# Attention scores on 64-row halves of the array, and both maximum matmuls of a slot moved to its head

## The diff under test

Each head now has a stack of its own rows: the even head of a pair lies on partitions 0 to 51, the odd one on 64 to 115, with its key bias and maximum rows, on the key side and the query side. The zero half of the query side goes. Every score matmul contracts 52 rows that begin at partition 0 or 64, where it was 97 or 100 that began at 0. The rows of ones are written by memsets of whole stacks on VectorE, where two DMA did it. Within a pair, the maximum matmuls take the heads in swapped order, so that they use the other half than the exponent matmuls of their slot. The second maximum matmul moves from the end of the slot to its head: exponent tile 0, maximum matmul, exponent tile 1, maximum matmul, exponent tiles 2 and 3. The general path for other masks is changed alongside and does not run here.

```diff
@@ -51,7 +51,8 @@
 PAIRS = H // 2
 HH = H // 2
 PROWS = 6 * DK
-MASK_ROW = 2 * PROWS
+STRIP = 64
+MASK_ROW = PROWS
 MAX_ROW = MASK_ROW + 1
 SROWS = MAX_ROW + 3
 NSET = 3
@@ -60,6 +61,7 @@
 SCALE = float(DK) ** -0.5
 EPS = 1e-5
 FAR = 1.0e30
+ONES2 = 1.0019378662109375
 SKIP = 1.0e6
 WARM = 36
 CT = [(0, 128), (128, 128), (256, 64)]
...
@@ -145,7 +146,7 @@
         xnT = sb("xnT", [P, S], F32)
         valid = sb("valid", [P, 3, QT], F32)
         KSa = sb("KSa", [P, PAIRS * (SK + 3)], BF16)
-        QS = sb("QS", [P, NSET, PAIRS, 2, S], BF16)
+        QS = sb("QS", [P, NSET, PAIRS, S], BF16)
         VSf = sb("VSf", [P, NSET, 4, H * VCOL], F32)
         probs = sb("probs", [P, 8, 4 * S], F32)
         wmax = sb("wmax", [P, NWIN, QT, H], F32)
...
@@ -429,7 +430,7 @@
                 dst = path.ks(b, i)
                 src = kspread[st].rearrange("(s h d) n k -> h (d n) s k", h=2, d=DK)
                 for hp in range(2):
-                    eng.dma_start(dst[PROWS * hp:PROWS * (hp + 1), :, :], src[hp])\
+                    eng.dma_start(dst[STRIP * hp:STRIP * hp + PROWS, :, :], src[hp])\
                        .then_inc(s_ks[i if path.general else st], 16)
 
             def spread_q(path, b):
@@ -451,16 +452,17 @@
                     wait(eng, s_st, H * (b - NSET + 1))
                 src = qspread[st].rearrange("(s h d) n k -> h (d n) s k", h=2, d=DK)
                 for hp in range(2):
-                    eng.dma_start(QS[PROWS * hp:PROWS * (hp + 1), st, :, hp, :], src[hp]).then_inc(s_qs[st], 16)
+                    eng.dma_start(QS[STRIP * hp:STRIP * hp + PROWS, st, :, :], src[hp]).then_inc(s_qs[st], 16)
 
             def max_rows(path, b, half):
 
                 st, s0 = path.set_of(b), half * PAIRS // 2
                 wait(eng, s_mT, 2 * b + half + 1)
                 for c in range(3):
-                    dst = QS[MAX_ROW + c:MAX_ROW + c + 1, st, s0:s0 + PAIRS // 2, :, :]
-                    eng.dma_start(dst.rearrange("c s h q -> c (s h) q"), mT[HH * c:HH * (c + 1), half, :])\
-                       .then_inc(s_mr, 16)
+                    for hp in range(2):
+                        row, src = STRIP * hp + MAX_ROW + c, HH * c + HH // 2 * hp
+                        eng.dma_start(QS[row:row + 1, st, s0:s0 + PAIRS // 2, :], mT[src:src + HH // 2, half, :])\
+                           .then_inc(s_mr, 16)
 
             def store_x2(b):
                 wait(eng, s_x2, b + 1)
...
@@ -486,15 +483,9 @@
             load_ctx(padded, 1, 0)
             load_x()
 
-            quarter = (SK + 3) // 4
-            quarters = KSa[:, :].rearrange("p (s k) -> p s k", k=quarter)
-            eng.wait_ge(s_rowpat, 2)
-            eng.dma_start(quarters[MAX_ROW:SROWS], ones_row[0:3, 0:quarter].unsqueeze(1)
-                          .broadcast_to([3, 4 * PAIRS, quarter])).then_inc(s_const, 16)
-            eng.wait_ge(s_fill, NSET)
-            q_ones()
             spread_k(padded, 0, 0)
             spread_q(padded, 0)
+            eng.wait_ge(s_fill, 3)
             stack_k(padded, 0, 0)
             stack_q(padded, 0)
             eng.wait_ge(s_flag, 1)
@@ -503,8 +494,9 @@
 
                 every = KSa[:, 0:NSET * PAIRS * KPAD].rearrange("p (s k) -> p s k", k=KPAD)
                 eng.wait_ge(s_kbias, 1)
-                eng.dma_start(every[MASK_ROW:MAX_ROW, :, 0:WKEYS],
-                              keybias[:, :].unsqueeze(1).broadcast_to([1, NSET * PAIRS, WKEYS])).then_inc(s_const, 16)
+                for row in (MASK_ROW, STRIP + MASK_ROW):
+                    eng.dma_start(every[row:row + 1, :, 0:WKEYS],
+                                  keybias[:, :].unsqueeze(1).broadcast_to([1, NSET * PAIRS, WKEYS])).then_inc(s_const, 16)
                 spread_k(padded, 1, 0)
                 spread_q(padded, 1)
                 stack_k(padded, 1, 0)
...
@@ -632,7 +628,8 @@
                     wait(eng, s_mT_ps, 2 * b + half - 1)
                 c = mp_chain.at(2 * b + half)
                 src = (rowmax[:, :, :] if path.general else wmax[:, b % 2, :, :])[:, :, HH * half:HH * (half + 1)]
-                c.next(eng.tensor_scalar(mrest[:, 0], src, -1.0, None, ALU.mult))
+                c.next(eng.tensor_scalar(mrest[:, 0].rearrange("p q (j s) -> p q j s", j=2),
+                                         src.rearrange("p q (s j) -> p q j s", j=2), -1.0, None, ALU.mult))
                 c.next(eng.tensor_copy(mparts[:, half, :, 0, :], mrest[:, 0]))
                 c.next(eng.tensor_tensor(mrest[:, 1], mrest[:, 0], mparts[:, half, :, 0, :], ALU.subtract))
                 c.next(eng.tensor_copy(mparts[:, half, :, 1, :], mrest[:, 1]))
...
@@ -1046,28 +1043,31 @@
                         eng.wait_ge(s_qs[0], 32 * (b + 2))
                     else:
                         eng.wait_ge(s_qs[b % NSET], 32 * (b // NSET + 1))
-                    eng.wait_ge(s_const, 48)
+                    eng.wait_ge(s_const, 32)
                 if not path.general:
+                    h ^= 1
                     wait(eng, s_mx, n - 1)
                 elif k >= 2:
                     eng.wait_ge(s_mgen, 257 * b + 2 * (k - 2) + 1)
-                eng.matmul(ps_s[k % 2][:, 0:WKEYS], QS[0:MAX_ROW, path.set_of(b), h // 2, h % 2, P * q:P * (q + 1)],
-                           path.ks(b, i)[0:MAX_ROW, h // 2, :], start=True, stop=True).then_inc(s_sc, 1)
+                r = STRIP * (h % 2)
+                eng.matmul(ps_s[k % 2][:, 0:WKEYS], QS[r:r + MAX_ROW, path.set_of(b), h // 2, P * q:P * (q + 1)],
+                           path.ks(b, i)[r:r + MAX_ROW, h // 2, :], start=True, stop=True).then_inc(s_sc, 1)
 
             def first_scores_for_max(h):
 
                 if h == 0:
                     for loaded in (s_ks[0], s_qs[0]):
                         eng.wait_ge(loaded, 32)
-                    eng.wait_ge(s_const, 48)
+                    eng.wait_ge(s_const, 32)
 
                     eng.wait_ge(s_k_r, 1)
                     eng.wait_ge(s_q_r, 1)
                 if h >= 2:
                     eng.wait_ge(s_mx, 2 * (h - 1))
-                for q in range(QT):
-                    eng.matmul(ps_t[h % 2][:, 512 * q:512 * q + WKEYS], QS[0:MAX_ROW, 0, h // 2, h % 2, P * q:P * (q + 1)],
-                               padded.ks(0, 0)[0:MAX_ROW, h // 2, :], start=True, stop=True).then_inc(s_sc, 1)
+                r = STRIP * (h % 2)
+                for q in range(QT):
+                    eng.matmul(ps_t[h % 2][:, 512 * q:512 * q + WKEYS], QS[r:r + MAX_ROW, 0, h // 2, P * q:P * (q + 1)],
+                               padded.ks(0, 0)[r:r + MAX_ROW, h // 2, :], start=True, stop=True).then_inc(s_sc, 1)
 
             def turn_max(b, half, free):
                 wait(eng, *free)
@@ -1078,28 +1078,30 @@
                                         identb[:, :])
                 ins.then_inc(s_mT_ps, 1)
 
-            def score_for_exp(path, b, r, j):
+            def score_for_exp(path, b, r, j, tiles=range(4)):
 
                 u, i = r // path.nw, r % path.nw
                 h, k = 4 * u + j, 4 * r + j
                 n = 16 * path.nw * b + k
-                if path.general:
-                    if k == 0:
-                        eng.wait_ge(s_mr, 96 * (b + 1))
-                elif h % HH == 0:
-                    eng.wait_ge(s_mr, 96 * b + 48 * (h // HH + 1))
-
-                if k >= 2 or not path.general:
-                    wait(eng, s_ex, n - 1)
-                dst, st = ps_t[k % 2], path.set_of(b)
-                for t in range(4):
+                if 0 in tiles:
+                    if path.general:
+                        if k == 0:
+                            eng.wait_ge(s_mr, 192 * (b + 1))
+                    elif h % HH == 0:
+                        eng.wait_ge(s_mr, 192 * b + 96 * (h // HH + 1))
+
+                    if k >= 2 or not path.general:
+                        wait(eng, s_ex, n - 1)
+                dst, st, row = ps_t[k % 2], path.set_of(b), STRIP * (h % 2)
+                for t in tiles:
                     ins = eng.matmul(dst[0:TILE + 1, S * t:S * (t + 1)],
-                                     path.ks(b, i)[0:SROWS, h // 2, TILE * t:TILE * t + TILE + 1],
-                                     QS[0:SROWS, st, h // 2, h % 2, :], start=True, stop=not path.general)
+                                     path.ks(b, i)[row:row + SROWS, h // 2, TILE * t:TILE * t + TILE + 1],
+                                     QS[row:row + SROWS, st, h // 2, :], start=True, stop=not path.general)
                     if path.general:
                         ins = eng.matmul(dst[0:TILE + 1, S * t:S * (t + 1)], identb[0:TILE + 1, 0:TILE + 1],
                                          biasT[0:TILE + 1, 4 * i + t, :], start=False, stop=True)
-                ins.then_inc(s_st, 1)
+                if 3 in tiles:
+                    ins.then_inc(s_st, 1)
 
             def weigh_v(path, b, r, tiles=range(4)):
 
@@ -1218,9 +1220,13 @@
 
                     ahead, last = b + 2 < B, b == B - 1
```

(39 more changed lines are left out.)

## The computation

```python
Q, K, V = (proj(q, w_q), proj(k, w_k), proj(v, w_v))        # q: layernorm(x); k, v: ctx
scores = jnp.einsum('bhqd,bhkd->bhqk', Q, K) / jnp.sqrt(jnp.float32(dk))
scores = jnp.where(mask == 0, NEG, scores)
attn = jax.nn.softmax(scores, axis=-1)
out = jnp.einsum('bhqk,bhkd->bhqd', attn, V)
...
x = x + jnp.tanh(g_xattn[0]) * attention(layernorm(x), ctx, mask)
x = x + jnp.tanh(g_ffn[0]) * experts(layernorm(x))           # 8 experts, the best 2 of each token, 320 rows each
```

## Baseline

| what | value |
| --- | --- |
| time, median of 3 runs | 395.67 us (391.65 to 395.86) |
| span of the profiled execution | 392.4 us |
| TensorE (PE) busy | 328.0 us, 84% of the span |
| VectorE (DVE) busy | 219.3 us, 56% |
| ScalarE (ACT) busy | 190.3 us, 48% |
| GpSimd (POOL) busy | 171.3 us, 44% |
| exponent activations, L852 | 128 of 1024 ns |
| maximum reductions, L1413 | 224 of 570 ns |
| maximum matmuls, L1054 | 224 of 341 ns |
| exponent matmuls, L1096 | 512 of 280 ns |

### One profiled run, no edit

One profiled execution on the slowest core, in us unless ns is written; L12 is line 12 of the kernel. 1 busy time (PEld: TensorE's weight loads), 2 busy tenths in 40 slices (PEclk: granted clock), 3 DMA queues, 4 the chain that ended last, 5 costly groups with the idle time before them and its releaser, 6 DMA issues. The chain is left out here.

```text
span 392.4 us, 7316 instructions
## 1 busy us (share of the span) xinstructions
PE 328.0 (84%) x2536; PEld 198.8 (51%) x2536; DVE 219.3 (56%) x566; ACT 190.3 (48%) x299; POOL 171.3 (44%) x405
## 2 busy tenths in 40 slices
PE   0805859999999999999999999998728599999940
PEld 0502415555666666655656655554413367777730
DVE  6563667778778778878878788721130033222210
ACT  1201106776777767777677676784301023333220
POOL 4531303301416726536446247172447034466644
PEclk9965557999999999999999999996866999999985
DMA  4972376842734634535615702020000321212221
GB/s 123 256 155 29 114 150 131 207 100 88 162 80 138 138 78 159 120 76 164 125 42 164 155 20 87 17 88 18 1 18 12 76 65 15 20 17 25 22 20 11
DMA packets 48818, 34.18 MB, mean 87 GB/s; under 512 B 4497, under 2 KB 45143, under 8 KB 48775
## 3 DMA queue, kind: packets, MB, share of 16 engines
q1 hardware_dynamic: 41511, 29.76, 30.3%
q0 software_dynamic: 3968, 2.53, 5.0%
q10 hardware_dynamic: 3296, 1.37, 1.7%
HBM read 20.32 MB, written 13.95 MB: 87 GB/s over the span
## 5 line engine op out<-in xcount | busy, mean ns | idle before, releaser
L852 ACT ACTIVATE probs<-ps_t 101x1024 f32<-101x1024 f32 x128 | 130.9, 1024 | 60.1 <-PE ps_t L1096 59.3
L1413 DVE TENSOR_REDUCE wmax<-ps_s 128x1 f32<-128x401 f32 x224 | 125.7, 570 | 36.6 <-PE ps_s L1054 33.4
L1117 PE MATMUL ps_o<-probs,VSf 100*32 100x256 f32 (+1 forms) x1024 | 83.8, 398 | 1.0 <-ACT OT L860 0.9
L1096 PE MATMUL ps_t<-QS,KSa 100*101 100x256 bf16 x512 | 80.4, 280 | 0.5 <-DVE wmax L1419 0.5
L1054 PE MATMUL ps_s<-KSa,QS 97*128 97x401 bf16 x224 | 76.3, 341 | 0.9 <-DVE wmax L1413 0.8
L1096 PEld LDWEIGHTS ps_t<-QS,KSa 100*101 100x101 bf16 x512 | 62.2, 132 | 14.6 <-issue 6.7
L782 POOL DMA_INDIRECT out_dram<-probs,slot_to x24 | 36.5, 1521 | 27.9 <-ACT probs L977 18.8
L1054 PEld LDWEIGHTS ps_s<-KSa,QS 97*128 97x128 bf16 x224 | 21.7, 97 | 47.3 <-DVE wmax L1413 24.0
L1658 DVE TENSOR_TENSOR probs<-ps_t,probs 128x320 f32<-128x320 f32 x32 | 15.7, 492 | 44.5 <-ACT probs L969 44.5
L969 ACT ACTIVATE probs<-ps_t 128x320 f32<-128x320 f32 x32 | 14.0, 438 | 53.4 <-PE ps_t L1324 53.4
L635 POOL TENSOR_SCALAR mrest<-wmax 128x16 f32<-128x16 f32 x16 | 4.3, 271 | 80.6 <-issue 59.2
(11 more groups left out here) (161 smaller groups left out, 382.3 us busy)
## 6 DMA issues: line engine op xcount, KB each, us to landing
KSa<-kspread SPq DMA_DIRECT2D x16, 300.8 KB, 5.2
QS<-qspread SPq DMA_DIRECT2D x16, 192.0 KB, 3.5
kspread<-kparts SPq DMA_DIRECT2D x8, 300.8 KB
W1S<-in_L_ffn_W_dram SPq DMA_DIRECT2D x8, 256.0 KB
W2S<-in_L_ffn_W_dram SPq DMA_DIRECT2D x8, 256.0 KB
W3S<-in_L_ffn_W_dram SPq DMA_DIRECT2D x8, 256.0 KB
kspread<-kparts SPq DMA_DIRECT2D x8, 200.5 KB
probs<-in_mask_1x1xSxS_ik_dram SPq DMA_DIRECT2D x1, 1601.0 KB, 9.7
```

The source lines that it names most:

```text
L852: eng.activation(probs[0:TILE + 1, (4 * r + j) % 8, :], ps_t[(4 * r + j) % 2][0:TILE + 1, :], ACT.Exp, scale=SCALE).then_inc(s_ex, 1)
L1096: ins = eng.matmul(dst[0:TILE + 1, S * t:S * (t + 1)], path.ks(b, i)[0:SROWS, h // 2, TILE * t:TILE * t + TILE + 1], QS[0:SROWS, st, h // ...
L1117: ins = eng.matmul(ps_o[VCOL * j:VCOL * (j + 1), 0:S], path.vs(b, i, t)[0:d, VCOL * h:VCOL * (h + 1)], probs[0:d, (4 * r + j) % 8, S * t:S ...
L1413: eng.tensor_reduce(wmax[:, b % 2, k % 2, k // 2:k // 2 + 1], ps_s[k % 2][:, 0:WKEYS], AX.X, ALU.max)\
```

## Timing with the edit

New time over old: 1.2727, so slower.

The changed kernel takes 507.67 us (median; 500.49 to 510.5), the kernel before 395.09 us in the same comparison: a ratio of 1.2727, 95% interval 1.2611 to 1.2842. The changed kernel is slower by more than a quarter.

The account below looks back on a forecast made before the run. The prediction took TensorE to bound the slots, with VectorE binding next if all maximum matmul work hid. It summed 395.7 - 15 (0.13 us x 112 slots) + 1 (longer memsets) = 382 us, range 367 to 396.

Parts of the forecast that it names:

- up to 0.44 would hide: Slots: the two maximum matmuls' steps, 0.18 and 0.26 us, could run beside exponent matmuls, lowering TensorE's slot by at most 0.44 us.
- VectorE would become the bound: Slots: if all hides, VectorE's 1.44 us of work a slot binds, so at most 0.29 us a slot comes back.
- about 15 us would come back: Slots: about half of the possible gain was expected, 0.13 us in each of 112 slots, 15 us less.
- the first of the sum: Slots: with all maximum matmul work hidden beside exponent matmuls, TensorE's slot falls by at most 0.44 us.
- The one way to a slower end that was named: Slots: the halves do not overlap and each head waits some 0.05 us for VectorE, giving 402 us; slower by over 1%: 0.13.
- The wait for VectorE: Slot head: TensorE stands at the second maximum matmul until the previous slot's reduction frees its buffer; about half the gain remains.
- The start: Before the mask work: longer memsets add some 1 us, while the rows of ones written by DMA go.
- The longer memsets: At the start: 3208 words take an estimated 2.76 us, where 2048 words took 1.76 us.

## Afterwards

### Why the prediction was wrong

The forecast was 382 us, range 367 to 396: of the 1.45 us that TensorE needs for a slot (one head of one batch) up to 0.44 would hide, VectorE would become the bound, and about 15 us would come back over 112 slots. Measured were 507.67 us against 395.09.

**The main cause.** TensorE ran most of the slots at 1.2 GHz instead of 2.4 GHz, because score matmuls over 49 and 52 rows of the array's 128, in place of 97 and 100, did not bring its clock up. The direct evidence: with the 64-row stacks alone, in the old order, TensorE was busy 300.00 of 300 us, its clock stood at 0.50 throughout, and the kernel took 544.11 us (one execution); with the new order alone, at full height, the clock was 1.00 over 180 us of slots and the kernel took 411.86 us. With both, 507.67; with neither, 395.44. So the height costs about 149 us in the old order and 96 us in the new one; the order costs 16 us at the full height (20 between the fastest executions, 409.31 and 389.1 us) and gains 36 at the half, where it puts more work side by side. Adding a full-height matmul to each slot took 68.5 us off the changed kernel (439.15 us).

Two things stay open. The falls of the clock from 1.00 to 0.50 in the changed kernel stood behind stands of TensorE of 1.12 to 1.54 us at a change of batch, so it is shown that slots with the low matmuls did not lift the clock, and not that they would lose it without a stand. And no run has matmuls of the lower height without any of them side by side. That this overlap loses the clock is unlikely, but not excluded: with the stacks alone, where one maximum matmul a slot starts together with an exponent matmul and the other score matmuls start one after another, the clock stayed at 0.50; with a full-height matmul added to each slot, the overlapping ones ran at 1.00 for 140 us.

**The step that failed** was the first of the sum: "If all of it hides, TensorE's slot falls by at most 0.44 us". It took every duration of the kernel before, all at 2.4 GHz, as the duration after, so that the sum has no term for the clock. The steps at the clock that was granted are 1.03 us for the scores and 1.01 us for the weighing of V, 2.04 us for a slot without side work instead of 1.45 - 0.13 = 1.32. The row read for the bound, 20.00 of 20 us busy at a clock of 1.00, showed the clock, and the prediction did not ask what held it there.

**The halves run at the same time, as forecast.** Exponent and maximum matmul start within 0.01 us of each other (71.10 and 71.11). Where the changed kernel had the full clock, its six score matmuls took 0.57 us (136.84 to 137.41) against 0.88 before, so 0.31 us of the possible 0.44 do hide. The run with a full-height matmul added to each slot, at the full clock for 140 us on end, gives the same: a slot without side work of 1.46 us, less 0.32 for the added matmul, is 1.14 against 1.45. The Trainium skill, TensorE: Matmul & The Clock Gate, "The mechanism" (of packing small matmuls), says that matmuls on different rows of the array run side by side; this trace agrees, with the starts 0.01 us apart. The one way to a slower end that was named, halves that do not overlap (402 us), is thus not what happened.

**The wait for VectorE: there, but VectorE was no bound.** In the changed kernel at 1.2 GHz VectorE is busy 30.63 of 60 us and bounds nothing. At the full clock, with the move alone at full height, TensorE does stand at the second maximum matmul, as forecast: 0.40 us between two starts that lie 0.11 us apart without the wait, and 1.88 us a slot instead of 1.72, 0.16 x 112 = 18 us; the median time shows 16.4. VectorE was busy 130.02 of 180 us there, so it is the order of its work that makes TensorE wait, and not the sum of it. With the full-height matmul added to each slot of the change, 72 exponents in 140 us at the full clock are 1.94 us a slot. Less 0.32 for the added matmul that is 1.62, and without it a slot would take at least this, since the added matmul may fill some of the waits. Against 1.72 the change would then be worth at most 0.10 x 112 = 11 us, an estimate from these rows, if the clock were kept. 15 us had been forecast, so by this estimate the gain was put too high even beside the clock.

**The start.** The longer memsets cost what was said (3208 words took 2.73 us; 2.76 were estimated), and the mask work began 1.02 us later (15.72 against 14.70 us). But the first maxima came 0.71 us earlier (33.13 against 33.84), as the first score matmul waited for the key bias by DMA in both. The slots' first maximum matmul came 1.2 us later (61.2 against 60.0), which is next to nothing of the 110.6 us between the profiled executions.

**On the clock.** TensorE was as busy with score matmuls of 49 and 52 rows, 60.00 of 60 us at 1.2 GHz, as with those of 97 and 100 rows, 20.00 of 20 us at 2.4 GHz. The Trainium skill, TensorE: Matmul & The Clock Gate, "What's actually happening", says that the gate is set by how busy the engine has been recently. If busy is what the profile calls busy, the clock would have been up by that rule; the rows differ, and they decide.

### What to carry to other kernels

Before splitting matmuls over halves of the array, read the granted clock of the stretch: what packing saves can be lost several times over if the clock goes from 2.4 to 1.2 GHz with it (395 to 508 us here, against an estimated gain of at most 11 us). Try the packing alone and the move alone, since the sum of both hides which one lost the clock. And do not pull a matmul ahead in an in-order queue to where its buffer is freed last: at the full clock that cost 16 us by itself (411.86 against 395.44 us).

### What the runs showed of the hardware

A TensorE that is busy all the time, with no wait for 300 us, can stay at 1.2 GHz: it did so with score matmuls on 64-row stacks in the old order. The clock also depended on where it came from: with a burst of full-height matmuls ahead of the slots and one more added to each slot, slots of the same program ran at 1.00 from 76 to 94 us and, after a stand of 1.73 us, at 0.50 from 100 to 120 us, busy 17.81 of 18 and 20.00 of 20 us. The kernel before has a small case of it: after a wait of 1.70 us, exponent matmuls of 100 rows and the weighing of V ran at 0.50 from 268 to 278 us, busy 2.00 of every 2 us, although the same mix had run at 1.00 up to 266 us.
